# Expert weights loaded in quarters of a half set, one quarter to a recurrence step, and one more place for a half set

## The chip, the cores and the metric

The kernel runs as one program on 8 cores of one Trainium2 chip. Two cores share each of the four batches; nothing is exchanged between cores. The time is that of the slowest core in device microseconds. Before the change it is 1169.54 us, the median of 3 runs (1168.38 to 1170.57).

## The reference

`x` is (4, 512, 256): 4 batches, 512 tokens, width 256. Four layers are added to it in turn, each a conditioning block followed by a feed-forward block:

```
x = x + moe0(adaln(x, cond))          # low-rank adapter, 8 small experts, top 2
x = x + experts1(lstm(x, cond))       # LSTM over 512 tokens, then 2 shared + 8 routed experts, 256->1024->256
x = x + experts2(rnn_cell(x, cond))   # one tanh cell a token, then 8 experts 256->256, top 2
x = x + experts3(adapter(x, cond))    # gelu adapter, shared and selected gated experts, layernorm
```

What decides the shape of the kernel is the LSTM of the second layer. Its step t is

```
gates = x[t] @ Wx + b + h @ Wh        # 256 -> 4*256
c = sigmoid(f) * c + sigmoid(i) * tanh(g)
h = sigmoid(o) * tanh(c)
```

and each step needs the one before. Each of the ten experts of that layer computes `gelu(norm(y) @ W1 + b1) @ W2 + b2` for every token, weighted by gates.

## The kernel before, in words

Each core runs the recurrence of its whole batch (512 steps) and everything behind it for half of the batch's tokens. All weights are held as a sum of two f16 parts, high and low, so each product is three matmuls.

The tokens are cut into three windows of steps, 0 to 230, 230 to 386 and 386 to 512 (`WINDOWS`). The work of a window behind the recurrence is a *chunk*. Chunk 0 is computed within the steps 230 to 386, chunk 1 within 386 to 512, and chunk 2 behind the last step, in the tail. `chunk_plan` writes out which pieces of a chunk go into which step: stages `up` and `down` are the two products of expert e of the second layer, `exp2` and `hid3` the experts of the third and fourth. All four compute engines follow the same plan. A `slot()` is one step of the recurrence, and in chunk 2 it is empty.

The weights of the experts are twelve *sets* of two halves, e = 0 to 9 for the ten experts (half 0 is W1, read by `up`; half 1 is W2, read by `down`), 10 for `exp2`, 11 for `hid3`. Half a set is 128 x 4096 f16 values, 1 MB. During the first 230 steps the kernel splits them from f32 and stores them to `split_weights` in HBM. From then on each chunk loads all twelve again. In SBUF there are six places for a set (`EW[half][0..5]`). In the last chunk there are two more: `RESIDENT_PLACE`, over the input weights of the LSTM in `WH` and `WL`, which are done with when the last tile's input products are made, and `INPUTS_PLACE`, over the input products `XP`, free when the last step has read them. `USES` says which place a set has in a chunk and how often the place was loaded before; `before` names the set that was in it.

All these loads are issued by the SP engine from one queue, strictly in the order of the loop at the end of `block.sync`: for each chunk q, for each set e, wait until the place is free (`a_fill`, `d_fill`: the semaphores of PE's finished `up`, and `down`, `exp2` or `hid3`), issue half 0, wait, issue half 1 (`half_set`). PE waits for a landing in `loaded` before it reads a half for the first time. A half of a set is one DMA with rows of 8 KB, except at the resident place, where it is two of 512 KB. `l_pre[2]` is the semaphore that PE raises at the end of each step's products.

PE's, DVE's and ACT's order is given by the plan and by the recurrence step, which stands ahead of each slot's pieces. PE's matmuls of a step are at L1515 (inputs), L1502 (low parts) and L1507 (high parts). L1573 is the helper that all products of the chunks go through.

Of the kernel before, what the change touches and what calls it, by code (L numbers as in the profile page):

```python
# [18 lines left out]
T = 512  # L19
# [9 lines left out]
E = 8  # L29
# [13 lines left out]
RESIDENT_PLACE, INPUTS_PLACE = NB, NB + 1  # L43
# [235 lines left out]
def uses_of_places():  # L279


    held, uses = {}, {}
    for q in range(NQ):
        for e in range(NEW):
            at = (q * NEW + e) % NB if q < NQ - 1 else e % (NB + 2)
            uses[q, e] = at, held.get(at, 0)
            held[at] = held.get(at, 0) + 1
    return uses
# [5 lines left out]
def before(q, e):  # L294

    at, k = USES[q, e]
    return next((x for x in USES if USES[x] == (at, k - 1)), (-1, 0))
# [18 lines left out]
def adaln_lstm_moe(nc, a, out, split):  # L316
    with ExitStack() as ctx:
# [86 lines left out]
        w_in = [[sem(f"w_in{h}{i}") for i in range(NB + 2)] for h in range(2)]  # L404
# [37 lines left out]
        def place(q, e):  # L442
            return USES[q, e][0]

        def loads(q, e):
            return USES[q, e][1] + (place(q, e) >= SPLIT_NB)

        def load_count(q, e):
            return 16 * loads(q, e) * (2 if place(q, e) == RESIDENT_PLACE else 1)

        def set_half(half, at):
            if at == RESIDENT_PLACE:
                o = OFF["Wx_g"] + half * HW
                return WH[:, o:o + HW], WL[:, o:o + HW]
# [4 lines left out]
        def ew(half, q, e, at, n):  # L459
            hi, lo = set_half(half, place(q, e))  # L460
            return hi[:, at:at + n], lo[:, at:at + n]
# [56 lines left out]
        def _(sp):  # L518
# [68 lines left out]
            def half_set(q, e, half):  # L587
                at = place(q, e)
                if at == RESIDENT_PLACE:
# [9 lines left out]

            for q in range(NQ):  # L600
                for e in range(SPLIT_NB if q == 0 else 0, NEW):

                    if place(q, e) == RESIDENT_PLACE:
                        sp.wait_ge(d_fill, d_at(("tile", TILES - 1), "xp", GC - 1) + 1)
                    if place(q, e) == INPUTS_PLACE:
                        sp.wait_ge(l_pre[2], T)
                    q0, e0 = before(q, e)
                    part = ("chunk", q0)
                    if q0 >= 0 and e0 >= NE1:
                        sp.wait_ge(d_fill, d_at(part, "exp2" if e0 == NE1 else "hid3", E - 1) + 1)  # L610
                    elif q0 >= 0:
                        sp.wait_ge(a_fill, a_at(part, "up", (e0 + 1) * UP - 1) + 1)
                    half_set(q, e, 0)
                    if 0 <= e0 < NE1 and q0 >= 0:
                        sp.wait_ge(d_fill, d_at(part, "down", e0) + 1)
                    half_set(q, e, 1)

                if q:
                    rows_out(q - 1)
            rows_out(NQ - 1)  # L620
            sp.wait_ge(st_out, 16 * NQ)
            for half in range(2):
                for i in range(NB + 2):
                    q, e = [x for x in USES if USES[x][0] == i][-1]
                    sp.wait_ge(w_in[half][i], load_count(q, e))
# [812 lines left out]
        def _(pe):  # L1438
# [210 lines left out]
            def chunk(q, slot):  # L1649
# [3 lines left out]
                def loaded(half, e):  # L1653

                    if loads(q, e):
                        pe.wait_ge(w_in[half][place(q, e)], load_count(q, e))
# [379 lines left out]
```

## Time and profile before

| | before |
|---|---|
| median of the runs | 1169.54 us |
| profiled execution | 1168.25 us |
| span of its slowest core (core 6) | 1166.2 us |
| spans of the eight cores | 1154.1 to 1166.2 us |
| PE busy, weight loads busy | 90%, 81% of the span |
| DVE, ACT busy | 75%, 50% |
| granted TensorE clock, mean of core 6 | 0.541 |
| DMA: moved, mean rate | 144.12 MB, 124 GB/s |

The span is from the first to the last instruction of a core; the profiled execution's own time is 2.05 us above it. A share of busy time is a mean over the whole run. The recurrence fills all but the first 58 us and the last 96 us, and in it all engines work in turn within a step of about 2 us. The granted clock is 0.5 of full speed (1.2 GHz) through the recurrence and mostly 1.0 (2.4 GHz) in the tail. "issue" as a releaser means that the profile shows nothing that an engine waited for.

### The profile page before, as it was taken

The numbers are of one execution on the slowest core, as the hardware profiler recorded it, in microseconds if no ns is written. First come the engines' busy times: TensorE is split into PE (matmuls) and PEld (weight loads), VectorE is DVE, ScalarE is ACT, GpSimd is POOL, SyncE is SP. The second block draws the span as 40 slices with busy tenths as digits, with TensorE's granted clock in tenths as the row PEclk, the third lists the DMA queues.
The fourth block names the chain that finished last, engine by engine and source line by source line (L and its number), as shares of the span: only waits on it lengthen the run. The fifth ranks groups of instructions, "written<-read, shape, count | busy, mean of one in ns | idle before, by whom it ended". The sixth has DMA issues, their size and how long they took to land.

```text
span 1166.2 us, 56225 instructions; the slowest of 8 cores (1154.1 to 1166.2 us)
## 1 busy us (share of the span) xinstructions
PE 1047.8 (90%) x22273; PEld 947.8 (81%) x22273; DVE 876.6 (75%) x6977; ACT 578.9 (50%) x3226; POOL 22.6 (2%) x41
## 2 busy tenths in 40 slices
PE   7599999999989998889999999998999989998685
PEld 2378888888878887789999998987999988877674
DVE  1688888888888888877777777788777767787355
ACT  1354655565555565545555554434555544334541
POOL 1001000000000200000000000000000000000000
PEclk9655555555555555555555555555555555555987
DMA  9402345455355553372232331110144540133700
GB/s 272 147 4 70 122 149 170 140 165 173 116 185 176 183 175 110 112 273 75 76 148 100 123 147 40 75 67 12 39 152 175 187 161 30 75 105 117 262 34 3
DMA packets 40372, 144.12 MB, mean 124 GB/s; under 512 B 4610, under 2 KB 5282, under 8 KB 31917
## 3 DMA queue, kind: packets, MB, share of 16 engines
q1 hardware_dynamic: 39629, 139.63, 35.2%
q8 instruction: 174, 2.85, 1.0%
q0 software_dynamic: 480, 0.92, 0.3%
q14 instruction: 89, 0.73, 0.2%
HBM read 114.58 MB, written 25.43 MB: 120 GB/s over the span
## 4 chain that ended last, share of the span: by engine, by line
PE 66%; DVE 13%; issue 11%; ACT 7%; DMA 2%; SPq 1%; DVEq 1%; POOL 0%; POOLq 0%
PE DP L1573 12%; PE LGA L1502 9%; PE LGA L1507 8%; PE AP L1573 6%; PE LGB L1507 6%; PE LGB L1502 6%; PE AP L1471 5%; PE LGO L1507 4%; PE LGO L1502 4%; DVE H L983 4%; ACT TC L728 3%; DVE LGO L970 3%; ACT TOG L725 2%; DMA EW<-in_resident 2%; ACT TG L723 1%
## 5 line engine op out<-in xcount | busy, mean ns | idle before, releaser
L723 ACT ACTIVATE TG<-LGA 128x3 f32<-128x3 f32 x512 | 88.5, 173 | 445.7 <-DVE LGA L970 445.4
L1502 PE MATMUL LGA<-H,WL 128*128 128x1 f16 x3072 | 199.9, 167 | 29.7 <-DVE H L983 11.3
L983 DVE SCALAR_TENSOR_TENSOR H<-TOG,TC 128x1 f16<-128x1 f32 x1024 | 144.1, 163 | 80.3 <-ACT TC L728 35.8
L1502 PEld LDWEIGHTS LGA<-H,WL 128*128 128x128 f16 x3072 | 161.2, 105 | 49.3 <-DVE H L983 40.8
L1502 PE MATMUL LGB<-H,WL 128*128 128x1 f16 x3072 | 194.3, 165 | 2.7 <-issue 2.7
L728 ACT ACTIVATE TC<-DC 128x1 f32<-128x1 f32 x1024 | 164.0, 201 | 6.5 <-DVE WORK L975 0.2
L1507 PE MATMUL LGA<-H,WH 128*128 128x2 f16 x3072 | 160.3, 167 | 2.5 <-issue 1.9
L1502 PEld LDWEIGHTS LGB<-H,WL 128*128 128x128 f16 x3072 | 161.3, 104 | 1.0 <-issue 1.0
L1507 PE MATMUL LGB<-H,WH 128*128 128x2 f16 x3072 | 153.0, 165 | 2.2 <-issue 2.2
L975 DVE SCALAR_TENSOR_TENSOR WORK<-TG 128x2 f32<-128x2 f32 x1024 | 139.0, 158 | 6.5
L970 DVE TENSOR_REDUCE LGA<-LGA 128x3 f32<-128x6 f32 x512 | 86.5, 169 | 65.6 <-PE LGA L1507 56.3
L1507 PE MATMUL LGO<-H,WH 128*128 128x2 f16 x2048 | 125.6, 165 | 1.7 <-issue 1.7
L1502 PE MATMUL LGO<-H,WL 128*128 128x1 f16 x2048 | 125.7, 165 | 0.9 <-issue 0.9
L1507 PEld LDWEIGHTS LGA<-H,WH 128*128 128x128 f16 x3072 | 122.0, 105 | 4.7 <-issue 3.8
L1507 PEld LDWEIGHTS LGB<-H,WH 128*128 128x128 f16 x3072 | 121.7, 104 | 2.4 <-issue 2.4
L1515 PE MATMUL LGA<-XP,IDH 128*128 128x6 f16 x512 | 103.0, 201 | 20.7 <-ACT TG L723 11.1
L1573 PE MATMUL AP<-QH,EW 128*128 128x115 f16 (+2 forms) x896 | 119.2, 259 | 2.1 <-issue 2.1
L1573 PE MATMUL DP<-GH,EW 128*128 128x115 f16 (+2 forms) x896 | 118.9, 258 | 0.8 <-DVE GL L1193 0.6
L1515 PEld LDWEIGHTS LGA<-XP,IDH 128*128 128x128 f16 x512 | 79.1, 154 | 44.0 <-ACT TG L723 33.6
L970 DVE TENSOR_REDUCE LGO<-LGO 128x2 f32<-128x4 f32 x512 | 86.7, 169 | 20.4 <-PE LGO L1507 3.1
L1573 PE MATMUL AP<-QL,EW 128*128 128x115 f16 (+2 forms) x448 | 97.9, 257 | 4.1 <-issue 4.1
L1573 PE MATMUL DP<-GL,EW 128*128 128x115 f16 (+2 forms) x448 | 98.2, 258 | 0.2 <-issue 0.2
(307 smaller groups left out, 2641.5 us busy)
## 6 DMA issues: line engine op xcount, KB each, us to landing
EW<-split_weights SPq DMA_DIRECT2D x62, 1024.0 KB, 7.6
EW<-in_stream SPq DMA_DIRECT2D x48, 512.0 KB, 4.2
split_weights<-EW SPq DMA_DIRECT2D x48, 512.0 KB, 5.6
EW<-in_factors SPq DMA_DIRECT2D x32, 256.0 KB, 4.8
EW<-in_factors SPq DMA_DIRECT2D x8, 512.0 KB, 13.0
EW<-in_resident SPq DMA_DIRECT2D x7, 512.0 KB, 14.1
XP<-split_weights SPq DMA_DIRECT2D x2, 1024.0 KB, 6.3
EW<-in_tmpw SPq DMA_DIRECT2D x6, 256.0 KB, 7.7
```

Source lines behind the costliest of these rows:

```text
L723: A_.activation(TG[:, 4 * c:4 * c + 3], (LGA, LGB)[c][:, 8:11], ACT.Tanh, scale=1.0 / 128).then_inc(l_gate[c], 1)
L725: A_.activation(TOG[:, :], LGO[:, 8:10], ACT.Tanh, scale=1.0 / 128).then_inc(l_gate[2], 1)
L728: A_.activation(TC[:, c:c + 1], DC[:, c:c + 1], ACT.Tanh, scale=0.5).then_inc(l_tanh[c], 1)
L970: V.tensor_reduce(bank[:, 8:8 + m], bank[:, 0:2 * m].rearrange("p (m v) -> p m v", v=2), AX.X, ALU.add).then_inc(summed, 1)
L975: V.scalar_tensor_tensor(WORK[:, 2 * c:2 * c + 2], TG[:, 4 * c:4 * c + 2], 1.0, TG[:, 4 * c + 2:4 * c + 4], ALU.add, ALU.mult, accum_out=D ...
L983: V.scalar_tensor_tensor(h16[:, c, 0:1], TOG[:, c:c + 1], 1.0, TC[:, c:c + 1], ALU.add, ALU.mult).then_inc(l_hi[c], 1)
L1471: ins = PE.matmul(AP_[1][:, b * R + rr:b * R + rr + 1], src[:, b * P:(b + 1) * P], HID[:, C + c:C + c + 1], start=row_ == 0 and b == 0, st ...
L1502: ins = PE.matmul(bank[:, 2 * k:2 * k + 1], wh(WL, c, at + k), h[:, 2 * c:2 * c + 1], start=False, stop=False)
L1507: ins = PE.matmul(bank[:, 2 * k:2 * k + 2], wh(WH, c, at + k), h[:, 2 * c:2 * c + 2], start=False, stop=c == C - 1 and k == m - 1)
L1515: PE.matmul(bank[:, 0:2 * m], IDH[:, :], inputs, start=True, stop=False)
L1573: return PE.matmul(dst, l_, r_, start=start and j == 0, stop=stop and j == 3 * len(terms) - 1)
```

## The change

Three things change, all in what SP loads from `split_weights`:

1. Half a set is loaded by four DMAs of 256 KB (`QUARTERS`), each a column range of the high and the low part: rows of 1 KB, or 2 KB in `WH` and `WL`. Ahead of each quarter SP waits for a step of the recurrence (`l_pre[2]`): `since` gives the first step, from the plan, and each next quarter waits for one step more. For sets that are loaded behind the last step there is no such wait.
2. In the last chunk half 0 has one more place, `RECURRENT_PLACE`, over the recurrent weights `Wh` in `WH` and `WL`, free after the last step. Places are therefore counted by half; set 8's half 0 goes there, and the halves 0 of sets 9 to 11 one place lower than before.
3. `LOAD_ORDER` replaces the order of the loop: in the last chunk set 6 comes ahead of 4 and 5, and sets 8 to 11 in the order in which their places come free.

```diff
-RESIDENT_PLACE, INPUTS_PLACE = NB, NB + 1
+RESIDENT_PLACE, INPUTS_PLACE, RECURRENT_PLACE = NB, NB + 1, NB + 2
@@ uses_of_places
     for q in range(NQ):
         for e in range(NEW):
-            at = (q * NEW + e) % NB if q < NQ - 1 else e % (NB + 2)
-            uses[q, e] = at, held.get(at, 0)
-            held[at] = held.get(at, 0) + 1
+            for half in range(2):
+                at = (q * NEW + e) % NB
+                if q == NQ - 1:
+                    at = e if e < NB + 3 - half else e - (NB + 3 - half)
+                uses[q, e, half] = at, held.get((at, half), 0)
+                held[at, half] = held.get((at, half), 0) + 1
@@
+LOAD_ORDER = [[(e, half) for e in range(SPLIT_NB if q == 0 else 0, NEW) for half in range(2)] for q in range(NQ - 1)]
+LOAD_ORDER.append([(e, half) for e in (0, 1, 2, 3, 6, 4, 5, 7) for half in range(2)] +
+                  [(8, 0), (9, 0), (8, 1), (10, 0), (9, 1), (11, 0), (10, 1), (11, 1)])
+
+QUARTERS = 4
+
+def step_of(q, stage, i):
+    for k, items in enumerate(PLAN["chunk", q]):
+        if any(x[0] == stage and x[1] == i and x[2] == x[3] - 1 for x in items):
+            return WINDOWS[q][1] + k
+    raise ValueError(stage)
+
+def since(q, e, half):
+    q0, e0 = before(q, e, half)
+    if USES[q, e, half][0] > RESIDENT_PLACE or q0 == NQ - 1:
+        return None
+    if USES[q, e, half][0] == RESIDENT_PLACE:
+        return since(NQ - 1, 3, 1) + QUARTERS * (1 + half)
+    if q0 < 0:
+        return WINDOWS[0][1] + 1 + QUARTERS * (2 * (e - SPLIT_NB) + half)
+    if e0 >= NE1:
+        return step_of(q0, "exp2" if e0 == NE1 else "hid3", E - 1) + 1 + QUARTERS * half
+    return step_of(q0, "down", e0) + 1 if half else step_of(q0, "up", (e0 + 1) * UP - 1) + QUARTERS
@@ block.sync
             def half_set(q, e, half):
-                at = place(q, e)
-                if at == RESIDENT_PLACE:
-                    for dst, part in zip(set_half(half, at), range(2)):
-                        sp.dma_start(dst, split[e, half, :, part * HW:(part + 1) * HW]).then_inc(w_in[half][at], 8 * 2)
-                    return
-                dst = XP[:, half * 2 * HW:(half + 1) * 2 * HW] if at == INPUTS_PLACE else EW[half][at][:, :]
-                sp.dma_start(dst, split[e, half]).then_inc(w_in[half][at], 16)
+                at, begin = place(q, e, half), since(q, e, half)
+                for k in range(QUARTERS):
+                    if begin is not None and begin + k < T:
+                        sp.wait_ge(l_pre[2], begin + k + 1)
+                    if at in (RESIDENT_PLACE, RECURRENT_PLACE):
+                        v, w, o = k // 2, HW // 2, k % 2 * (HW // 2)
+                        dst, src = set_half(half, at)[v][:, o:o + w], split[e, half, :, v * HW + o:v * HW + o + w]
+                    else:
+                        w, o = HW // QUARTERS, k * (HW // QUARTERS)
+                        whole = XP[:, half * 2 * HW:(half + 1) * 2 * HW] if at == INPUTS_PLACE else EW[half][at][:, :]
+                        dst, src = (x.rearrange("p (v c) -> p v c", v=2)[:, :, o:o + w] for x in (whole, split[e, half]))
+                    sp.dma_start(dst, src).then_inc(w_in[half][at], 16)
...
             for q in range(NQ):
-                for e in range(SPLIT_NB if q == 0 else 0, NEW):
...
-                    half_set(q, e, 0)
-                    if 0 <= e0 < NE1 and q0 >= 0:
-                        sp.wait_ge(d_fill, d_at(part, "down", e0) + 1)
-                    half_set(q, e, 1)
+                for e, half in LOAD_ORDER[q]:
+                    free(q, e, half)
+                    half_set(q, e, half)
```

`free` holds the same waits for a place as the loop had, by half, and for the recurrent place the one for the last step.

SP's order in the last chunk, before the last step and behind it. `EW05` is half 0 of place 5 and `EW15` half 1 of it; `WH` and `WL` are the places over the LSTM's weights, `XP` the one over the inputs; the brackets name the semaphores waited for (`l_preo` is `l_pre[2]`). Before:

```order
L594 DMA EW03<-split_weights 128x4096 [waits a_fill]
L594 DMA EW13<-split_weights 128x4096 [waits d_fill]
L594 DMA EW04<-split_weights 128x4096 [waits d_fill]
L594 DMA EW14<-split_weights 128x4096
L594 DMA EW05<-split_weights 128x4096 [waits d_fill]
L594 DMA EW15<-split_weights 128x4096
L591 DMA WH<-split_weights 128x2048 [waits d_fill]
L591 DMA WL<-split_weights 128x2048
L591 DMA WH<-split_weights 128x2048
L591 DMA WL<-split_weights 128x2048
```

And after:

```order
L634 DMA EW03<-split_weights 128x2x512 [waits l_preo,a_fill]
L634 DMA EW03<-split_weights 128x2x512 [waits l_preo] x3
L634 DMA EW13<-split_weights 128x2x512 [waits l_preo,d_fill]
L634 DMA EW13<-split_weights 128x2x512 [waits l_preo] x3
L634 DMA WH<-split_weights 128x1024 [waits l_preo,d_fill]
L634 DMA WH<-split_weights 128x1024 [waits l_preo]
L634 DMA WL<-split_weights 128x1024 [waits l_preo] x2
L634 DMA WH<-split_weights 128x1024 [waits l_preo,d_fill]
L634 DMA WH<-split_weights 128x1024 [waits l_preo]
L634 DMA WL<-split_weights 128x1024 [waits l_preo] x2
L634 DMA EW04<-split_weights 128x2x512 [waits l_preo,d_fill]
L634 DMA EW04<-split_weights 128x2x512 [waits l_preo] x3
```

Each load has become four, each waits for a step, and set 6 (`WH`, `WL`) has moved ahead of sets 4 and 5.

SP's order from the last step on, places `XP` first. Before:

```order
L594 DMA XP<-split_weights 128x4096 [waits l_preo]
L594 DMA XP<-split_weights 128x4096
L594 DMA EW00<-split_weights 128x4096 [waits a_fill]
L594 DMA EW10<-split_weights 128x4096 [waits d_fill]
L594 DMA EW01<-split_weights 128x4096 [waits a_fill]
L594 DMA EW11<-split_weights 128x4096 [waits d_fill]
```

And after:

```order
L634 DMA XP<-split_weights 128x2x512 [waits l_preo]
L634 DMA XP<-split_weights 128x2x512 x3
L634 DMA XP<-split_weights 128x2x512 [waits l_preo]
L634 DMA XP<-split_weights 128x2x512 x3
L634 DMA WH<-split_weights 128x1024 [waits l_preo]
L634 DMA WH<-split_weights 128x1024
L634 DMA WL<-split_weights 128x1024 x2
L634 DMA EW00<-split_weights 128x2x512 [waits a_fill]
L634 DMA EW00<-split_weights 128x2x512 x3
L634 DMA EW10<-split_weights 128x2x512 [waits d_fill]
L634 DMA EW10<-split_weights 128x2x512 x3
```

One half set more is sent at the last step, ahead of the first place that the tail's experts release, and no quarter but the first waits for anything. The orders of DVE, ACT and POOL don't change. PE's is the same but for expert 8's `up`, whose 48 matmuls read `WH` and `WL`.

## Rows read from the trace of the kernel before

**Rows 1.** Spans of the cores (us) and their mean granted TensorE clock.

```profile
core 0: 1165.7 us, clock 0.534
core 1: 1154.1 us, clock 0.542
...
core 6: 1166.2 us, clock 0.541
```

**Rows 2.** The page's chain that ended last, shares by engine.

```profile
PE 66%; DVE 13%; issue 11%; ACT 7%; DMA 2%; SPq 1%; DVEq 1%; POOL 0%; POOLq 0%
```

**Rows 3.** ACT's L728, two a step: count, duration in ns, first and last start.

```profile
L728 ACT ACTIVATE TC<-DC x1024: 185/202/204, 58.6 to 1070.7; 128x1 f32<-128x1 f32 x171
```

**Rows 4.** Waits of PE's weight loads, 500 to 1070 us: total us, times, longest.

```profile
PEld LGA L1507 <- issue: 3.6, 4, 1.5
...
PEld LGA L1502 <- issue: 3.0, 3, 1.3
PEld AP L1573 <- issue: 2.4, 2, 1.5
PEld LGB L1507 <- issue: 2.4, 2, 2.1
PEld LGO L1507 <- issue: 1.8, 1, 1.8
PEld DP L1573 <- issue: 1.7, 3, 0.7
PEld LGO L1502 <- issue: 1.0, 2, 0.7
PEld LGB L1502 <- issue: 1.0, 1, 1.0
```

**Rows 5.** The same from 60 to 500 us.

```profile
PEld LGA L1515 <- issue: 3.5, 8, 0.7
```

**Rows 6.** PE's weight loads in order, 959.5 to 963.5: start, us, [idle before <-releaser].

```profile
960.18 0.16 PEld L1507 LDWEIGHTS LGB<-H,WH 128*128 128x128 f16 x3
962.44 0.15 PEld L1507 LDWEIGHTS LGB<-H,WH 128*128 128x128 f16 x3 [2.10 <-issue]
```

**Rows 7.** The page's DMA queues: packets, MB, share of 16 engines.

```profile
q8 instruction: 174, 2.85, 1.0%
```

**Rows 8.** DMA queues from 955 to 960 us.

```profile
q1 hardware_dynamic: 229, 1.74, 90.2%
```

**Rows 9.** DMA queues from 955 to 961 us.

```profile
q8 instruction: 1, 0.02, 1.0%
```

**Rows 10.** Waits of PE's weight loads, 1080 to 1125 us.

```profile
PEld AP L1573 <- issue: 9.4, 3, 4.3
PEld DP L1573 <- issue: 1.3, 2, 1.0
```

**Rows 11.** DMA queues from 1090.7 to 1095.9 us.

```profile
q1 hardware_dynamic: 245, 1.75, 100.9%
```

**Rows 12.** DMA totals from 1088.4 to 1112.1 us.

```profile
DMA packets 1103, 7.48 MB, mean 316 GB/s; under 512 B 125, under 2 KB 203, under 8 KB 203
```

**Rows 13.** DMA queues, issues (KB, us to landing) from 206 to 213 us.

```profile
q1 hardware_dynamic: 560, 1.31, 56.4%
...
split_weights<-EW SPq DMA_DIRECT2D x1, 512.0 KB, 6.8
EW<-in_stream SPq DMA_DIRECT2D x1, 512.0 KB, 4.5
EW<-in_factors SPq DMA_DIRECT2D x1, 256.0 KB, 4.8
```

**Rows 14.** Waits of SP's queue, whole span.

```profile
SPq L594 <- PE DP L1573: 467.8, 28, 43.7
```

**Rows 15.** PE's weight loads in order, 1126.9 to 1127.1 us.

```profile
1126.98 0.16 PEld L1573 LDWEIGHTS DP<-EW,ZL 128*63 128x63 f16 x1
```

**Rows 16.** DMA issues of the whole span: KB each, median us to landing.

```profile
RW<-EW POOLq DMA_DIRECT2D x1, 115.0 KB, 2.1
```

More of the change, by code:

```diff
@@ L403, in adaln_lstm_moe @@
         split_out = [sem(f"split_out{i}") for i in range(SPLIT_NB)]
-        w_in = [[sem(f"w_in{h}{i}") for i in range(NB + 2)] for h in range(2)]
+        w_in = [[sem(f"w_in{h}{i}") for i in range(NB + 3 - h)] for h in range(2)]
         s_ln, s_lnp, s_lnT, s_ae, s_hc, s_h, s_hd = (
@@ L439, in pair, with place, loads, load_count @@
             return hi[:, at:at + n], lo[:, at:at + n]
[L442 to L449, printed above, removed]
+        def place(q, e, half):
+            return USES[q, e, half][0]
+        def loads(q, e, half):
+            return USES[q, e, half][1] + (place(q, e, half) >= SPLIT_NB)
+        def load_count(q, e, half):
+            return 16 * loads(q, e, half) * QUARTERS
         def set_half(half, at):
-            if at == RESIDENT_PLACE:
-                o = OFF["Wx_g"] + half * HW
+            if at in (RESIDENT_PLACE, RECURRENT_PLACE):
+                o = OFF["Wx_g"] + half * HW if at == RESIDENT_PLACE else 0
                 return WH[:, o:o + HW], WL[:, o:o + HW]
@@ L459, in ew @@
         def ew(half, q, e, at, n):
-            hi, lo = set_half(half, place(q, e))
+            hi, lo = set_half(half, place(q, e, half))
             return hi[:, at:at + n], lo[:, at:at + n]
@@ L598, in rows_out, with free @@
                 sp.dma_start(out[OWN_AT[q]:OWN_AT[q] + OWN[q], :], RW[q][0:OWN[q], :]).then_inc(st_out, 16)
-            for q in range(NQ):
-                for e in range(SPLIT_NB if q == 0 else 0, NEW):
[L603 to L612, printed above, removed]
-                    half_set(q, e, 0)
-                    if 0 <= e0 < NE1 and q0 >= 0:
-                        sp.wait_ge(d_fill, d_at(part, "down", e0) + 1)
-                    half_set(q, e, 1)
+            def free(q, e, half):
+                at, (q0, e0) = place(q, e, half), before(q, e, half)
+                part = ("chunk", q0)
+                if at == RESIDENT_PLACE:
+                    sp.wait_ge(d_fill, d_at(("tile", TILES - 1), "xp", GC - 1) + 1)
+                if at in (INPUTS_PLACE, RECURRENT_PLACE):
+                    sp.wait_ge(l_pre[2], T)
+                if q0 >= 0 and e0 >= NE1:
+                    sp.wait_ge(d_fill, d_at(part, "exp2" if e0 == NE1 else "hid3", E - 1) + 1)
+                elif q0 >= 0 and half == 0:
+                    sp.wait_ge(a_fill, a_at(part, "up", (e0 + 1) * UP - 1) + 1)
+                elif q0 >= 0:
+                    sp.wait_ge(d_fill, d_at(part, "down", e0) + 1)
+            for q in range(NQ):
+                for e, half in LOAD_ORDER[q]:
+                    free(q, e, half)
+                    half_set(q, e, half)
                 if q:
@@ L622, in _ @@
             for half in range(2):
-                for i in range(NB + 2):
-                    q, e = [x for x in USES if USES[x][0] == i][-1]
-                    sp.wait_ge(w_in[half][i], load_count(q, e))
+                for i in range(NB + 3 - half):
+                    q, e, _ = [x for x in USES if USES[x][0] == i and x[2] == half][-1]
+                    sp.wait_ge(w_in[half][i], load_count(q, e, half))
         @block.gpsimd
@@ L1653, in loaded @@
                 def loaded(half, e):
-                    if loads(q, e):
-                        pe.wait_ge(w_in[half][place(q, e)], load_count(q, e))
+                    if loads(q, e, half):
+                        pe.wait_ge(w_in[half][place(q, e, half)], load_count(q, e, half))
                 def uT(i, j, last):
```

8 lines of the change are left out of this document (4 added, 4 removed).

## Prediction, as written before the result was known

> **What bounds the kernel now.** I read the spans of the cores first, then the chain that ended last, then what PE's weight loads wait for in three stretches, and last what the DMA engines carried while they waited. The profiled execution took 1168.25 us, 2.05 above its slowest core's span of 1166.2. The same program takes 1154.1 us on core 1 and 1165.7 on core 0 [rows 1]: 12 us of spread between cores that run one instruction stream, so something irregular is in it. The chain is PE for 66% and "issue" for 11%, and weight DMAs hardly appear [rows 2]. The recurrence fills 58.6 to 1070.7 us with 512 steps, 1.98 us a step [rows 3]; whatever stops PE inside a step lengthens the run one for one.
>
> From 500 to 1070 us, where the half sets are loaded, PE's weight loads waited on "issue", for nothing that the profile shows, in these groups: 3.6, 3.0, 2.4, 2.4, 1.8, 1.7, 1.0 and 1.0 us, together 16.9 us, in 18 waits of up to 2.1 us [rows 4]. (L1515, the first matmul of a step, has small waits of its own and is left out.) Before 500 us, through 440 us of the same steps, the largest such group is that L1515, with no wait above 0.7 us [rows 5]. One of the long waits, at 960.18: the loads of L1507 stop in the middle of twelve like ones, none of which waits for anything, and go on at 962.44 [rows 6]. In that place PE can only be short of instructions. Its instructions come by DMA, on queue 8: 174 packets with 2.85 MB, 16 KB each, one in 6.7 us of the span [rows 7]. From 955 to 960 us queue 1, the weight loads', moved 1.74 MB and queue 8 nothing; in 955 to 961 queue 8 shows its one packet [rows 8, 9]. So the fetch stood behind two half sets of 1 MB that had been queued together, PE ran dry, and went on once the packet had come. I take it that all 16.9 us have this cause.
>
> The tail behind the recurrence has the same waits: 9.4 + 1.3 = 10.7 us between 1080 and 1125 us, one of 4.3 [rows 10]. From 1090.7 to 1095.9 queue 1 moved 1.75 MB and queue 8 nothing [rows 11].
>
> **The change, part by part.**
> *Quarters, one to a step.* 62 + 2 loads of 1 MB and four of 512 KB become 264 of 256 KB. In the recurrence SP holds each one back until PE has finished one more step. At the rate of the tail's loads, 316 GB/s [rows 12], a quarter takes 0.26 / 316 = 0.83 us, and the next one is sent 1.98 us later, so a fetch finds 0.83 us of traffic in front of it, not up to the 5 us of rows 8. What does PE bear without stopping? From 206 to 213 us queue 1 moved 1.31 MB in three DMAs [rows 13], five times a quarter, in a stretch where no wait of more than 0.7 us is shown. The bounds: nothing of the 16.9 us goes if a queued DMA of any size stops a fetch; all of it goes if the first case of rows 13 holds for every fetch. I take 15 of 16.9, near the upper end, for that row is the nearest. The kernel ends with its slowest core, and the others had less of this stall: core 0 is 0.5 us shorter than core 6 and may have lost less to it. For that I take 2 us off: **−13 us**.
>
> *Cost of issuing.* SP has 198 DMAs more to issue. It waited 467.8 us for `down` products alone in half_set [rows 14], so it has the time; nobody waits for SP but through a landing. The plan of steps gives each load's due step: the tightest is the first, set 3's first half, sent over steps 231 to 234 and used at step 260. No load in the recurrence is left with less than 25 steps (50 us). A slower landing costs nothing there: 0, with a bound of 0.
>
> *The order of the last part and the place over Wh.* Set 6 (resident place) moves ahead of sets 4 and 5; all are used after step 541, so nothing waits. Set 8's first half goes over the recurrent weights, right at the end of the recurrence, so 3 MB are queued there instead of 2, and 6 MB instead of 7 are behind the first experts' places. PE's stream is the same instruction for instruction, with other operands in 48 matmuls of expert 8. The rest of the tail's loads wait for nothing but their place, as before: they are *not* paced.
>
> *The tail's stalls.* The bytes that stand in front of a fetch there stay about the same (12 quarters, then 4 at each released place). A fetch in the tail did not wait for everything: between 1090.7 and 1095.9 it waited for 1.75 MB, while far more was queued (7.48 MB went through in one burst of 23.7 us [rows 12]). So it waits for some number of DMAs or packets, or for some number of bytes. If DMAs count, quarters shrink the wait to a quarter and all 10.7 us go; if bytes count, nothing goes. No row tells these apart: 0 to −10.7, and I take the middle, **−5**.
>
> The Trainium skill ("DMA: Bandwidth & Descriptors", Queues, rings and completion order) states that each engine takes turns between the queues that have work, a whole packet of some 9 to 17 descriptors at a time. By that rule a fetch waits for one DMA at most, 3.3 us for 1 MB; the 5 us of rows 8 disagree in size, though not in kind. By the rule a quarter would delay a fetch by 0.83 us in the tail too, and the sum would be the second rival's.
>
> *Sum.* 1168.25 − 13 − 5 = 1150.25 for an execution like the profiled one; the median of the runs, 1169.54, is 1.3 above that one: **1151.5 us**.
>
> **The rivals.**
> *1. The tail keeps its stalls* (bytes count, not DMAs). For it: 1.75 MB in front of one fetch and 1.74 in front of the other, in both places more than a single DMA. Against: in the tail a good part of the queue was still behind the fetch when it was served. 1168.25 − 13 + 1.3 = 1156.5 us.
> *2. The tail loses them all.* A wait is for the DMA under way, and each is a quarter as long: 1168.25 − 13 − 10.7 + 1.3 = 1145.9 us. For it: the same row on the queue behind the fetch. Against: rows 8.
> *3. The change doesn't do what it says:* a fetch is late whenever loads are in flight, and now they are in flight in 8 of about 10 to 13 steps of an expert. Then small delays replace large ones, and the 16.9 us come back in pieces: 1166 to 1170 us. For it: the groups of rows 4 lie on all lines of the step. Against: before 500 us queue 1 was as busy and no such waits show [rows 5].
> *4. Slower: quarters don't overlap in the tail, and PE waits for data.* In place of rows of 8 KB a quarter has rows of 1 KB (2 KB in the resident places). Set 10 is first read where the expert products end, at 1126.98 [rows 15], at 1116.3 without the 10.7 us of stalls. By then 36 quarters must have landed since 1070.7: 1.27 us each. At 0.83 us they do, 15 us early. If each had to land before the next began, the shortest landing of a small load is 2.1 us [rows 16] and that of 256 KB 4.8 [rows 13]; with 2.1 the 36th lands at 1146.3, PE waits 30 us, and the whole is 1168.25 − 13 − 10.7 + 30 + 1.3 = 1175.9 us. It gives a slower kernel from (45.6 + 13 + 10.7) / 36 = 1.93 us a quarter on. For it: no load with 1 KB rows of that size is in the trace. Against: the three DMAs of rows 13 overlapped, with rows of 2 and 4 KB.
> The Trainium skill (same page, Bandwidth) speaks against the change here: it advises DMAs of 1 MiB or more for three quarters of the peak and has 64 KB at about a third of it. By its fixed 2.0 us a DMA, unoverlapped, a quarter would take 2.6 us and the tail would wait 48 us; the bursts in this trace don't show such gaps between DMAs.
>
> **How the numbers follow.** The forecast has 0.60, the first rival 0.17, the second 0.10, the third 0.06, the slower one 0.07. The forecast's own range is 1147 to 1155. To leave out no more than 2 in 10, the range reaches down to 1144 (second rival, with 2 us of scatter) and up to 1162 (first rival, with a third of the recurrence's stalls kept: 1156.5 + 5.6). What a measurement here can tell from no change is about 0.2%, 2.3 us. Faster: 0.60 + 0.17 + 0.10 + a third of the third rival = 0.89; the same 0.04; slower 0.07.
>
> **What would show it.** Right: PE's loads waiting on "issue" from 500 to 1070 us sum to under 4 us with none above 1 us; the spread between cores falls from 12 us to under 7; the landing of a quarter is near 2 to 3 us; the granted clock in the recurrence is what it was. The tail is told by the groups L1573 <- issue: about 5 us of them left is my forecast, 10 or none the rivals. Wrong: waits of 0.3 to 1 us on every line of the step (third rival); in the tail, waits of PE for the first matmul of exp2 or of an expert (the fourth); or a core without these stalls that is as slow as before, which would mean that they hid another limit.

## The result, and the profile after

Four runs of the changed kernel took 1152.74 to 1157.03 us, median 1155.03; before, in the same rounds, 1168.96. The ratio is 0.988 with a 95% interval of 0.9867 to 0.9893: 1.2% faster, 13.9 us. The forecast was 1151.5, the range 1144 to 1162. A second time, beside experiments e10 and e11, the same code had a median of 1157.82 against 1169.06, ratio 0.9914 (0.99 to 0.9927): 11.2 us. So the gain is 11 to 14 us, and the forecast lay 3.5 and 6.3 us under the two medians. Below, each kernel is compared with the kernel before in the same set of rounds, and differences of a few us are read within one set alone.

The profiled execution took 1157.03 us, the longest of the four. Spans of all cores, and from the page the chain and the issues of the half sets' loads:

```profile
core 0: 1149.0 us, clock 0.542
core 1: 1146.0 us, clock 0.541
...
core 7: 1155.2 us, clock 0.536
```
```profile
PE 67%; DVE 13%; issue 10%; ACT 7%; DMA 1%; SPq 1%; DVEq 1%; POOL 0%; POOLq 0%
```
```profile
q1 hardware_dynamic: 100109, 139.64, 40.0%
...
q8 instruction: 174, 2.85, 1.0%
...
EW<-split_weights SPq DMA_DIRECT2D x244, 256.0 KB, 4.1
```

The spread between cores is 9.2 us (1146.0 to 1155.2) where it was 12 [rows 1]. "Issue" in the chain fell from 11% to 10% [rows 2]. PE's instructions are the same 174 fetches of 2.85 MB [rows 7].

The waits of PE's weight loads in the recurrence's second part, 500 to 1070 us, of the slowest core (total us, times, longest), to be read against [rows 4] (L1507 is now L1549, L1502 is L1544, L1573 is L1615, and the left-out L1515 is L1557):

```profile
PEld LGA L1557 <- issue: 3.4, 7, 0.7
...
PEld DP L1615 <- issue: 1.4, 2, 0.7
...
PEld LGA L1549 <- issue: 1.2, 1, 1.2
PEld AP L1615 <- issue: 1.2, 2, 0.9
PEld LGO L1549 <- issue: 1.0, 1, 1.0
...
PEld LGB L1549 <- issue: 0.6, 1, 0.6
```

The groups that held 16.9 us hold 5.8 (1.4 + 1.2 + 1.2 + 1.0 + 0.6, and 0.4 in a row not shown), 0.9 of it behind the recurrence's end, which is now at 1060. What is left has its place, behind bunches: SP's queue shows thirteen quarters sent one right after the other from 549.95 us (at step 254) and four more from 569.59 (at step 264), where one in a step was meant. Behind the first bunch PE waits 0.5 to 1.1 us on five of the eight cores, though not on this one. Behind the second, on this core, one fetch came late enough that the loads of L1549 stopped after the first of six.

```profile
549.95 10.09 SPq L634 DMA_DIRECT2D EW<-split_weights  x13
```
```profile
569.59 2.44 SPq L634 DMA_DIRECT2D EW<-split_weights  x4
```
```profile
578.46 0.10 PEld L1549 LDWEIGHTS LGA<-H,WH 128*128 128x128 f16 x1
579.77 0.21 PEld L1549 LDWEIGHTS LGA<-H,WH 128*128 128x128 f16 x5 [1.21 <-issue]
```

The tail (here the time from the recurrence's end to the core's last instruction) hardly changed. Its waits from 1080 to 1125 us, to be read against [rows 10], and DMA from 1060 to 1103 us:

```profile
PEld AP L1615 <- issue: 7.0, 3, 3.0
PEld DP L1615 <- issue: 2.8, 3, 1.9
```
```profile
DMA packets 10469, 10.70 MB, mean 249 GB/s; under 512 B 653, under 2 KB 9947, under 8 KB 10459
...
q1 hardware_dynamic: 10459, 10.57, 83.8%
```

The same 43 us behind the recurrence's end of the kernel before, 1070 to 1113 us, carried as much:

```profile
DMA packets 1538, 10.66 MB, mean 248 GB/s; under 512 B 173, under 2 KB 251, under 8 KB 251
```

9.8 us of stalls stand where 10.7 stood. The recurrence ended 10.5 us earlier, so this window begins 20 us behind its end where that of [rows 10] began 9 behind. From 10 to 54 us behind the end, the same stretch of the program, the waits on "issue" sum to 8.5 us a core before and 8.7 after. The table takes the same places of the program on every core: steps by ACT's first instruction of each, the tail from the last step's.

| us, mean of the 8 cores (lowest to highest) | before | after |
|---|---|---|
| start of step 0 to step 230 | 441.6 (440.9–442.8) | 441.8 (440.8–443.6) |
| steps 230 to 386 | 313.2 (312.1–314.4) | 311.1 (309.5–312.7) |
| steps 386 to 511 | 254.4 (251.7–256.7) | 245.1 (244.9–245.6) |
| tail, from step 511 | 95.6 (93.1–97.2) | 94.8 (92.8–96.6) |
| PE's waits on "issue", 500 us to the recurrence's end, L1557's group left out | 14.4 (11.4–17.7) | 4.0 (2.2–5.7) |

The stalls fell by 10.4 us a core and the recurrence behind step 230 by 2.1 + 9.3 = 11.4: nearly all that those steps lost is stalls. (2.2 us of the last row is a floor of small waits, none above 0.7, that every kernel below keeps.) On the slowest cores, core 6 before and core 7 after, the same steps take 570.9 and 558.3 us, 12.6 less; the start and the first 230 steps 499.3 and 501.4; the tails 96.0 and 95.5.

Are these waits late instructions? They can be set against the packets of queue 8, on all eight cores. Before, from 500 us to the recurrence's end (L1515 left out), there are 97 waits on "issue" above 0.5 us, 100.3 us together. 79 of them, 87.2 us, end 2.0 to 2.7 us after a packet of queue 8 starts, and 16 of the other 18 are the floor (two waits of 0.7 a core). In the 5 us ahead of such a packet queue 1 moved 1.65 MB in the median, ahead of the other packets of that stretch 0.02 MB. Below, waits above 0.5 us that end in this way are called *fetch waits*. In the recurrence the change has 11 of them, 10.8 us on the eight cores together; in the tail they sum to 7.3 us a core before and 7.0 after. The rest of the tail's waits on "issue", some 6 us a core, is the same few places in every kernel but e7.

### The profile page after: what moved, and what is told of

It reads as the page before. It is cut to its first block, busy times and chain, and to the rows that moved or that the text cites. A ratio compares the mean times of both kernels' runs of the same rounds, so it can differ in the third digit from the quotient of the medians.

```text
span 1155.2 us, 56472 instructions; the slowest of 8 cores (1146.0 to 1155.2 us)
## 1 busy us (share of the span) xinstructions
PE 1051.1 (91%) x22273; PEld 950.4 (82%) x22273; DVE 877.9 (76%) x6977; ACT 578.8 (50%) x3226; POOL 22.2 (2%) x41
## 3 DMA queue, kind: packets, MB, share of 16 engines
q8 instruction: 174, 2.85, 1.0%
## 4 chain that ended last, share of the span: by engine, by line
PE 67%; DVE 13%; issue 10%; ACT 7%; DMA 1%; SPq 1%; DVEq 1%; POOL 0%; POOLq 0%
PE DP L1615 12%; PE LGA L1544 9%; PE LGA L1549 8%; PE AP L1615 6%; PE LGB L1549 6%; PE LGB L1544 6%; PE AP L1513 4%; PE LGO L1549 4%; PE LGO L1544 4%; DVE H L1025 4%; ACT TC L770 3%; DVE LGO L1012 3%; ACT TOG L767 2%; DMA EW<-in_resident 1%; DVE H L1028 1%
## 5 line engine op out<-in xcount | busy, mean ns | idle before, releaser
L1544 PE MATMUL LGA<-H,WL 128*128 128x1 f16 x3072 | 199.3, 167 | 27.1 <-DVE H L1025 10.7
L1544 PEld LDWEIGHTS LGA<-H,WL 128*128 128x128 f16 x3072 | 160.9, 105 | 46.2 <-DVE H L1025 39.4
L1544 PE MATMUL LGB<-H,WL 128*128 128x1 f16 x3072 | 193.9, 165 | 0.0
L1549 PE MATMUL LGA<-H,WH 128*128 128x2 f16 x3072 | 160.2, 167 | 2.4 <-issue 1.2
L1544 PEld LDWEIGHTS LGB<-H,WL 128*128 128x128 f16 x3072 | 161.1, 104 | 0.0
L1549 PE MATMUL LGB<-H,WH 128*128 128x2 f16 x3072 | 153.1, 165 | 1.3 <-issue 1.3
L1549 PE MATMUL LGO<-H,WH 128*128 128x2 f16 x2048 | 125.7, 165 | 1.1 <-issue 1.1
L1544 PE MATMUL LGO<-H,WL 128*128 128x1 f16 x2048 | 125.6, 165 | 0.0
L1549 PEld LDWEIGHTS LGA<-H,WH 128*128 128x128 f16 x3072 | 122.1, 106 | 3.3 <-DVE H L1028 1.6
L1549 PEld LDWEIGHTS LGB<-H,WH 128*128 128x128 f16 x3072 | 121.7, 104 | 1.5 <-issue 1.5
L1557 PE MATMUL LGA<-XP,IDH 128*128 128x6 f16 x512 | 103.1, 201 | 20.4 <-ACT TG L765 11.1
L1615 PE MATMUL DP<-GH,EW 128*128 128x115 f16 (+2 forms) x896 | 118.4, 258 | 0.7 <-issue 0.5
L1615 PE MATMUL AP<-QH,EW 128*128 128x115 f16 (+2 forms) x864 | 117.1, 262 | 0.8 <-issue 0.7
L1557 PEld LDWEIGHTS LGA<-XP,IDH 128*128 128x128 f16 x512 | 79.3, 155 | 43.8 <-ACT TG L765 33.5
L1615 PE MATMUL AP<-QL,EW 128*128 128x115 f16 (+2 forms) x432 | 96.2, 260 | 2.3 <-issue 2.3
L1615 PE MATMUL DP<-GL,EW 128*128 128x115 f16 (+2 forms) x448 | 98.0, 258 | 0.0
```

Of the source, the lines that this page charges most:

```text
L1544: ins = PE.matmul(bank[:, 2 * k:2 * k + 1], wh(WL, c, at + k), h[:, 2 * c:2 * c + 1], start=False, stop=False)
L1549: ins = PE.matmul(bank[:, 2 * k:2 * k + 2], wh(WH, c, at + k), h[:, 2 * c:2 * c + 2], start=False, stop=c == C - 1 and k == m - 1)
L1557: PE.matmul(bank[:, 0:2 * m], IDH[:, :], inputs, start=True, stop=False)
L1615: return PE.matmul(dst, l_, r_, start=start and j == 0, stop=stop and j == 3 * len(terms) - 1)
```

## Experiments

The theory (A): a fetch of PE's instructions waits behind the bytes of weight loads that SP has queued; how much is under way decides, and how large one DMA is does not. The rival (B): the size of a DMA decides, and quarters help because each is short. e1 to e4 share one set of rounds (the kernel before: 1170.51 us), so do e5 to e8 (1169.15), and e9 to e11 (1169.06); the ratios are to these. "Stalls" is the last row of the table, and "tails" the row above it, both from the profiled execution.

**e1: quarters, sent as soon as their place is free.**

```
-                    if begin is not None and begin + k < T:
-                        sp.wait_ge(l_pre[2], begin + k + 1)
```

> The change with its waits for recurrence steps left out: quarters, the new place and the new order stay, but each half set's four quarters are sent back to back as soon as its place is free. Theory A (a fetch of PE's instructions waits for the bytes that stand queued in front of it, cut or not): the stalls of the recurrence come back, 10 to 17 us of waits on issue in PE's weight loads from 500 to 1060 us on the slowest core, time 1163 to 1169 us. Theory B (it waits for one or a few DMAs, so that cutting them is what helps): these waits stay at 5 us or less, time 1153 to 1157 us.

Measured: 1164.57 us, ratio 0.9961 (0.9942 to 0.9981), in ten executions of 1163.44 to 1172.5. Stalls 5.8 to 19.9 us by core, from the profiled execution, which at 1171.41 us was a long one. The slowest core has single waits longer than any of [rows 4]:

```profile
PEld LGO L1552 <- issue: 3.6, 1, 3.6
...
PEld LGB L1552 <- issue: 2.9, 1, 2.9
```

Without the pace a third of the change's gain is left. Where the quarters of a half set or two are sent one right after the other, PE stops at least as long as behind whole loads: rival B falls as the main cause.

**e2: the place over Wh and the new order alone, whole loads, no pace.**

```
-QUARTERS = 4
+QUARTERS = 1
```
(and e1's edit; the due steps are left as they were, and a half set is one DMA of 1 MB again, or two of 512 KB where hi and lo lie apart)

> One part alone: the new place over the recurrent weights and the new order of loads, with whole half sets of 1 MB and no waits for steps. Both theories say that this part is worth nothing by itself, since no load was late before: 1166 to 1171 us, stalls of 10 to 17 us in the recurrence and 9 to 12 in the tail, as before. The rival for this part: 3 MB at once behind the last step delay the fetches of the tail further, 2 to 4 us slower than before.

Measured: 1168.9 us, ratio 0.9987 (0.9975 to 0.9999); stalls 10.5 to 17.8, tails 92.4 to 94.5. The place and the order are worth little, at most 0.25%. The tails are about 2 us shorter than before's (93.3 in the mean against 95.6), but the slowest core does not show it. Against e1, which differs from e2 by the cutting alone, the stalls are 15.3 us a core where e1 has 10.5. So cutting without pace did take about a third of them, more than the theory says; the two intervals of the time just overlap, and why it helped was not tested.

**e3: whole loads of 1 MB, at least four steps apart.**

```
+                        paced[0] = max(begin + k, paced[0] + 4)
+                        if paced[0] < T:
+                            sp.wait_ge(l_pre[2], paced[0] + 1)
```

> Pacing without cutting: half sets of 1 MB, each sent at least 4 steps after the one before. The bytes in front of a fetch are then at most 1 MB, some 3.5 us. PE bore bursts of 1.3 MB before the step 230 with waits under 1 us. Theory A and B both: single waits of 0.3 to 1 us where a fetch comes right behind a load, 2 to 6 us of them together from 500 to 1060 us, time 1154 to 1159 us: the pacing alone gives most of what the change gives. The rival (the cutting is needed as well): 8 us or more of waits, 1161 us or more. Tail as in the change, 10 to 12 us of waits.

Measured: 1156.87 us, ratio 0.9882 (0.9859 to 0.9906). Stalls 3.6 to 6.3; the slowest core:

```profile
PEld DP L1621 <- issue: 3.4, 4, 1.3
```
```profile
q1 hardware_dynamic: 39773, 139.63, 36.8%
...
EW<-split_weights SPq DMA_DIRECT2D x61, 1024.0 KB, 5.1
```

The whole gain is there with 61 DMAs where the change has 244. The pace makes it; the cut, given the pace, adds nothing that the time shows. One DMA of 1 MB, 5.1 us to its landing, does delay a fetch, but by no more than 1.3 us of PE's time (19 fetch waits on the eight cores, 15.0 us, where e4 below has none). In the tail, which no pace reaches, whole loads do better: the tails of e2 and e3 have means of 93.3 and 93.8 us and fetch waits of 5.9 and 6.1 us a core, those of e1 and e4, cut into quarters, 95.2 and 95.4 us and 6.9 and 7.8.

**e4: the change, each quarter at least one step behind the quarter before it, across half sets too.**

```
+                        paced[0] = max(begin + k, paced[0] + 1)
+                        if paced[0] < T:
+                            sp.wait_ge(l_pre[2], paced[0] + 1)
```

> The change, but with each quarter sent at least one step after the quarter before it, also where the planned steps of two half sets overlap (the change sends 12 quarters within 9 us around step 255 and pairs of quarters at other steps). Both theories: the waits on issue of 2 to 5 us that are left from 500 to 1060 us (the L1515 group aside) fall to 1.5 us or less on every core, 1 to 3 us faster than the change: 1151 to 1154 us. If what is left in the recurrence has another cause: no difference from the change. Tail waits 10 to 12 us, unchanged.

Measured: 1156.2 us, ratio 0.987 (0.9847 to 0.9894). Stalls 2.2 on seven cores, 2.5 on the other, and steps 230 to 386 take 309.5 to 309.8 us on all. Its slowest core, with the groups that the floor is made of:

```profile
PEld DP L1622 <- issue: 1.4, 2, 0.7
...
PEld DP L1760 <- issue: 0.4, 2, 0.2
PEld DP L1769 <- issue: 0.4, 2, 0.2
...
EW<-split_weights SPq DMA_DIRECT2D x244, 256.0 KB, 3.6
```

The recurrence is clean: only the floor is left and no fetch wait, so what the change has above it came from bunches. In the total it can't be told from the change: the slowest core is set by its first 230 steps (441.0 to 443.9) and its tail (93.8 to 98.2). The absolute time of 1151 to 1154 that I had expected missed.

**e5, e6, e7: bounds on what is under way in the tail.** Behind the recurrence a load waits for the landing of an earlier one. e5 and e7 have e4's recurrence and send quarters in pairs of 512 KB; e6 has e3's and whole loads.

```
+                    if (q, e, half) in t_in:
+                        ready, full = t_in[q, e, half][k // EACH], 16 * min(EACH, dmas(at))
+                        if k % EACH == 0:
+                            if len(sent) >= 2:
+                                sp.wait_ge(*sent[-2])
+                            sent.append((ready, full))
```
(e5; with 1 in place of 2 in e7 and e6)

> One quarter at least a step apart in the recurrence, and behind the last step (the loads of sets 7 to 11, 10 MB) SP waits for landings: it sends two quarters (512 KB) only when all but the last two quarters sent have landed, so at most 1 MB is under way. Theory A (bytes in front of a fetch): no fetch waits more than 1 MB, about 4 us at 259 GB/s; PE's waits on issue in the tail, 7 to 11 us now in single waits of 3 to 5, shrink to single waits under 2 us, 2 to 5 us together; the tail gets 4 to 6 us shorter: 1149 to 1153 us. Theory C (the tail's stalls are not fetches behind loads, but the fetch rate at the full clock or something else): the same waits stay, no faster.

> The loads of half sets whole (1 MB, rows of 8 KB), 4 steps apart in the recurrence, and in the tail one at a time: the next is sent when the one before has landed. The same bytes are under way at most as in the kernel with two pairs of quarters. Theory A: stalls of the tail like there, single waits under 2 us; but with one load at a time the landing time of about 2 us stands between loads, 1 MB in some 5.5 us, so that set 10 comes 2 to 6 us late: 1151 to 1157 us. Theory B (a fetch waits for a number of DMAs): the waits are shortest here, under 1 us each.

> As with two pairs of quarters in the tail, but only one pair (512 KB) under way. Theory A: fetches wait 2 us at most, no stall above 0.5 us in the tail; but a pair takes about 1.7 us of transfer and 2 of landing, 36 quarters take some 67 us where PE wants them within 45, and PE waits for weights instead: 1160 to 1172 us. This is the limit on how far the queue can be shortened.

Measured: e5 1151.66 us, ratio 0.9847 (0.9831 to 0.9864), tails 91.0 to 96.6; e6 1155.04, 0.988 (0.9864 to 0.9897), tails 88.3 to 94.7; e7 1177.23, 1.0073 (1.0049 to 1.0096), tails 115.3 to 127.5. DMA from 1070 to 1120 us in e7, its slowest core, then PE's and SP's waits there:

```profile
DMA packets 4959, 5.39 MB, mean 108 GB/s; under 512 B 317, under 2 KB 4438, under 8 KB 4950
```
```profile
1121.59 0.10 PEld L1637 LDWEIGHTS DP<-GH,EW 128*128 128x128 f16 x1 [17.38 <-issue]
```
```profile
SPq L653 <- DMA EW<-split_weights: 15.5, 4, 4.0
SPq L644 <- DMA EW<-split_weights: 15.4, 4, 4.6
```

With 512 KB under way the queue moved 108 GB/s and PE waited 17.4 us in one place. The profile puts this wait down to "issue" as well, but its cause is data: SP waits 3.9 us for every pair to land (15.5 / 4), and a load sent at 1116.62 us lands at 1121.53, 0.06 us before PE goes on. On core 3 PE waits 4.1 and 11.5 us for `down`'s weights and 10.6 for `exp2`'s. Fetch waits are nearly gone in e7's tail, 0.6 us a core. So few bytes under way do spare the fetches, and with 512 KB the weights are late.

With 1 MB (e5) the weights are in time, but the fetches are spared in part only. Its time is where theory A put it; its waits are not. The waits on "issue" from 10 to 54 us behind the end still sum to 9.1 us a core, with a longest of 3.2, where 2 to 5 were expected. Fetch waits are 6.3 us a core over the whole tail (7.9 in e8 below, of the same rounds, which has no bound). e6's tails are the shortest, 91.3 in the mean, with a longest fetch wait of 2.1 us. Its recurrence has 1.7 us more of stalls than e5's (3.9 against 2.2 in the mean), and its slowest core 5.2: with whole loads the recurrence loses what the tail gains, and its total is above e5's. e7's time missed the expected 1160 to 1172.

**e8: stores in the first 230 steps set apart.** e4, with each store of a split unit (512 KB, high and low parts) held back until four steps after the step in which the unit is due to be split.

```
+                sp.wait_ge(l_pre[2], LO_AT[i] + 4)
```

> The kernel with quarters at least a step apart, and in the first 230 steps each store of a split unit (512 KB) waits two steps after the loads with which it was sent together before (512 and 256 KB). The steps 0 to 230 take 440.5 to 444 us by core, 3 us of spread. Theory A: the longest queue in front of a fetch falls from 1.3 MB to 0.75, and every core comes to within 1.5 us of 440.5: 1 to 2.5 us faster than the kernel without it, 1152 to 1155 us. If the spread has another cause: no change.

Measured: 1154.45 us, ratio 0.9868 (0.9849 to 0.9887). Steps 0 to 230 take 440.5 to 442.0 on the cores, 441.0 to 443.9 in e4. The stores of 512 KB land in 4.3 us where they took 6.1. The spread of those steps drew in as expected. The total does not show it: by the ratios e8 is no faster than e4 (0.987), and its slowest core has a tail of 99.2 us.

**e9, e10, e11: the change again, the change with the tail bound, and everything.** e10 is the changed kernel with e5's edit and nothing else; e11 has e4's pace, e5's bound and e8's stores.

> The changed kernel again, beside the two kernels below, so that small differences can be read within one call. Both theories: ratio to the kernel before 0.987 to 0.989, tail of 93 to 97 us from ten microseconds behind the recurrence's end.

> The changed kernel with one thing more: behind the recurrence the quarters are sent in pairs of 512 KB, and the third pair waits until the first has landed, so at most 1 MB is under way. Pace in the recurrence as in the change. Theory A (the tail's term missed because all the free places' bytes are queued at once and the instruction fetches stand behind them): PE's fetch gaps in the tail fall from up to 5.0 us to mostly 2.4 or less, the time falls by 2 to 5 us, ratio 0.983 to 0.986. Theory B (the tail's fetch gaps do not depend on what is queued): ratio 0.987 to 0.989, as the change.

> The best version so far (each quarter at least one step after the quarter before it; behind the recurrence pairs of 512 KB with at most 1 MB under way) with each store of a low part in the first 230 steps four steps later than it could go, which drew the spread of those 230 steps in by 2 us. If the terms add: ratio 0.982 to 0.985, 1 to 2 us below the version without the later stores; if the slowest core is set by its tail alone: 0.984 to 0.986, no different from it.

Measured, all against 1169.06 us: e9 1157.82, ratio 0.9914 (0.99 to 0.9927); e10 1152.99, 0.9866 (0.9851 to 0.9881); e11 1151.12, 0.9863 (0.9836 to 0.989). e9 and e10 differ by one edit, which touches the tail alone, and their intervals don't meet: 4.8 us by the medians. The profiled execution of e10 was the longest of its five, 1161.16 us. There the change's bunches cost more: stalls of 5.5 us a core (9.9 on core 1, the slowest) against 3.5 in e9, and 2.0 us more in the steps 230 to 511. So e10's tails are compared with e9's, not its span. Core 2 of both, waits from 1070 to 1120 us; first e9, then e10:

```profile
PEld AP L1615 <- issue: 7.4, 3, 3.2
PEld DP L1615 <- issue: 4.2, 1, 4.2
```
```profile
PEld AP L1635 <- issue: 4.6, 4, 1.9
PEld DP L1635 <- issue: 1.8, 3, 0.7
```

The tails of e10 have a mean of 92.1 us (88.6 to 96.8), those of e9 96.2 (93.6 to 97.8). Fetch waits make a part of the 4.1 us: they sum to 7.7 us a core in e9's tails and 4.9 in e10's, and on e10's cores the tails are long where they are (9.7 us on core 4 with a tail of 96.8, 1.4 on core 3 with 88.7). The sum of all waits on "issue" hides this (9.0 and 8.3 us from 10 to 54 us behind the end), as a fixed wait of 1.6 us moves into that stretch when the tail gets shorter. The expected 2.4 us or less held for most fetch waits; the longest is 4.1. Another part goes with the clock. From 1070 to 1145 us, by core (us, PE busy, PE's granted clock, DMA share, GB/s), e9's cores 4 and 7 and then e10's:

```profile
core 4: us, PE busy (x), PEclk, DMA share, GB/s
1070.00:1145.00 75.00, 57.28 (x1091) 0.78 0.38 114
...
core 7: us, PE busy (x), PEclk, DMA share, GB/s
1070.00:1145.00 75.00, 56.13 (x1066) 0.84 0.34 102
```
```profile
core 4: us, PE busy (x), PEclk, DMA share, GB/s
1070.00:1145.00 75.00, 54.87 (x1049) 0.82 0.43 108
...
core 7: us, PE busy (x), PEclk, DMA share, GB/s
1070.00:1145.00 75.00, 53.16 (x1072) 0.91 0.36 105
```

The granted clock falls from 2.4 to 1.2 GHz for stretches at differing moments by core: 42.5 us of a tail in e9 and 35.9 in e10, in the mean. Over the 96 tails of twelve kernels (before, after and all but e7) a fitted line gives tail = 80.9 + 0.60 × fetch waits + 0.24 × time at the lower level, and leaves 1.1 us of scatter of 2.4. By it the fewer fetch waits give 1.7 of the 4.1 us and the clock 1.6; 0.8 us are in neither. That is a fit, not a cause: no run here changed the clock alone, and whether PE's gaps bring on the fall stays open.

The ratio expected of e9 (0.987 to 0.989) was missed by the change itself, and e10 came out between what the two theories had named. e11 is the fastest kernel by its median, 1151.12, but not apart from e10 by the intervals, so that its terms add is not shown. In its profiled execution every core has the floor of 2.2 us of stalls in the recurrence, and the spans are 1140.2 to 1148.8 us. Against the kernel before it is 1.4% faster (17.9 us), against the change 0.5% (6.7 us).

## Why the prediction was right, and where it missed

**The cause: right.** The waits on "issue" in the recurrence were PE short of instructions behind queued loads: 79 of the 81 above the floor end 2.0 to 2.7 us after a packet of queue 8 starts. e1 and e3 show it from both sides: cutting without pace keeps two thirds of them, pace without cutting removes most.

**The recurrence's term, −13: right.** Measured 11.4 us in the mean of the cores, 12.6 between the slowest ones. (The same recurrence in e9 and e10 was 11.7 and 9.7 us shorter than before's in the mean, so the term itself moves by 2 us from one execution to the next.) That 15 of the 16.9 us would go was too much: with the floor the slowest cores had 17.7 us and then 5.7, 12.0 less. The 2 us taken off were right by luck. The reason given was that other cores had less stall to lose; what came of it is that the slowest core after is another one, with 2.1 us more in the start and the first 230 steps.

**"The next one is sent 1.98 us later": missed.** It holds inside a half set, not between two. For this the due steps of the plan are read in the order in which SP sends: the first half of set 6 is due from step 242 but stands in SP's queue behind a half that is due at 251 to 254; the halves behind it are due then too, and thirteen quarters leave in 10 us. Further on the last two due steps of a half overlap the first two of the next, as at step 264, and four or five leave together. These bunches left the waits of 1.0 and 1.2 us; I had named a sum under 4 us with none above 1, and it is 5.8 (4.9 inside the recurrence) with one of 1.2. The plan had each load's due step; I read it for slack and not for overlaps. e4 puts it right, and it is worth 1.8 us a core of stalls (4.0 to 2.2).

**A quarter's landing: missed in size.** 4.1 us in the median over the span, 2 to 3 expected. Where the quarters are apart it is 3.6 (e4, tail included). "A slower landing costs nothing there" held: no wait of PE for weights in the recurrence.

**The tail's term, −5: missed.** This is the step that failed: it was about 0 (mean tail 95.6 to 94.8, and 96.2 the second time; stalls in it 8.5 and 8.7 us a core). I took the middle between "DMAs count" and "bytes count". The size of a DMA did not shorten the waits: fetch waits of the tail are 7.3 us a core before and 6.9 to 7.9 in the five kernels with unbounded quarters. The bytes go on as before: the same 12 quarters are queued at the recurrence's end, and 10.57 MB follow in 43 us in both kernels. That the tail's length stayed is also a sum of two small terms that I had put at nothing. By the mean tails of e2 and e3 against those of before, e1 and e4, the new place and order shorten the tail by about 2 us, and cutting the loads lengthens it by about as much. The first rival's 1156.5 us is the nearest of all the numbers to 1155.03 and 1157.82. Against it I had held that much of the queue was still behind the fetch when it was served; that is true and says nothing about how much was in front. The row that spoke for it was the one that I had listed: 1.75 MB in 5.2 us in front of one fetch in the tail [rows 11], as in the recurrence [rows 8], both more than any single DMA. e10 shows what a bound on the bytes is worth in the tail: −4.8 us, the size of the forecast's term, by an edit that the change doesn't have.

**The second rival** fell with this step. The rule of the Trainium skill ("DMA: Bandwidth & Descriptors", Queues, rings and completion order) that the engines take turns between queues, a packet at a time, would have had it come true: quarters alone would have freed the fetches. The traces disagree with that rule, in the recurrence (e1's single wait of 3.6 us with loads of 256 KB) and in the tail (up to 5.0 us on core 6 of the change).

**The third rival** (small delays in the place of large) fell: 14.4 us became 4.0.

**The fourth, slower, rival** fell. From the last step to 1103 us queue 1 moved 40 quarters in 43 us, 1.08 us each where 0.83 was assumed and 1.93 would have hurt, and no wait of PE for weights shows in the change's tail. The Trainium skill's advice of 1 MiB or more a DMA (same page, Bandwidth) is borne out in direction, for DMAs of 256 KB with rows of 1 KB against 1 MB with rows of 8 KB. Over the busiest 20 us of each core's tail the change moved 276 to 286 GB/s and the kernel before 347 to 364 (316 over the 23.7 us of [rows 12]); over 43 us both have the same mean, 249 and 248. Here the difference in rate hid behind PE. That it is near is shown by e7, where one pair at a time gave 108 GB/s and cost 26 us against e5 (1177.23 to 1151.66).

**The spread** fell to 9.2 us and not under 7. I had put all of it down to the stalls in the recurrence. With these gone (e4) it is still 8.3 us: the first 230 steps (2.9 us) and the tail (4.4), and e8 draws the first of these in. The spans of e10's eight cores lie 13.9 us apart in its profiled execution, with the change's bunches in the recurrence.

**The number.** The forecast's own range, 1147 to 1155, was missed by both medians. What came true is the first rival, which had a chance of 0.17; the outer range of 1144 to 1162 had been drawn to hold it.

**A slip in the count.** The change issues 196 loads more (264 against 68), not 198. Nothing rested on it.

## What to carry to other kernels

When PE waits on "issue" in the middle of a row of like instructions and the instruction queue shows one packet at its end, count the bytes that other queues had under way before that packet, and spread or bound the loads: space them where there is slack, and where there is none let a load wait for the landing of the one before the last. Don't cut them for this alone: whole loads spaced out gave the same time with a quarter of the DMAs. Cutting and spacing together kept the recurrence clean (e4), and cutting without spacing made the tail longer. When loads are paced by due steps, lay all due steps side by side in issue order, as one late entry makes a bunch of those behind it; and take the bound on bytes under way from the rate that the reader needs (512 KB was too few here, 1 MB enough).

## What the runs showed of the hardware that was not expected

- A quarter of 256 KB with 1 KB rows costs SP 0.5 to 0.7 us of issue when sent back to back, single ones 1.2 to 1.4, so thirteen take 10.1 us; a load of 1 MB with 8 KB rows costs 0.3 to 0.4.
- PE goes on 2.0 to 2.7 us after the packet of instructions starts that it was short of (79 waits before the change).
- With a bound of 512 KB under way the core's queue moved 108 GB/s at 3.9 us a pair; unbounded, the same quarters moved 249 in the change's tail. A bound of 1 MB costs rate too (190 GB/s from 1070 to 1110 us in e10, 212 in e9), and there the weights still came in time.
- PE bears one load of 1 MB in front of a fetch with at most 1.3 us of stall (e3), and 256 KB a step with none above the 0.7 of the floor (e4).
- In the tail the granted clock's time at the lower level differs by core and kernel (22.9 to 49.1 us, e7 left out) and goes with the tail's length at 0.24 us a us in the fit above.
- The same code measured twice came 2.8 us apart (1155.03 and 1157.82) while the kernel before, beside them, had 1168.96 and 1169.06. In the other two sets of rounds it had 1170.51 and 1169.15. The cause is open; it is why e9 was run beside e10.
